# A two-layer decoder: the attention loop laid out in five rounds, with the operand stacks passed through DRAM

## The chip, the cores and the metric

The kernel runs on one core of a Trainium2 chip. The metric is the time of one execution on the device, in microseconds. TensorE (PE) multiplies matrices, VectorE (DVE), ScalarE (ACT) and GpSimd (POOL) compute elementwise, and SyncE (SP) issues nearly all DMAs here. Engines wait for each other by semaphores, and each runs its own instructions in the order in which they are written.

## The reference, cut to what matters

Six blocks are added to x (4 batches, 512 tokens, 128 channels) in turn. The change touches the first one:

```python
x = x + _L0_attn_ref(_layernorm(x, axis=-1), ...)   # 16 heads of 8 channels, causal
# k_eff, v_eff: products of the small weights
q_lat = jnp.einsum('bhtd,hdl->bhtl', q, k_eff)
attn = jnp.einsum('bhtl,bsl->bhts', q_lat, c_kv) / math.sqrt(hs)
attn = jnp.where(causal_mask[None, None], -jnp.inf, attn)
attn = jax.nn.softmax(attn, axis=-1)
ctx = jnp.einsum('bhts,bsl->bhtl', attn, c_kv)
y = jnp.einsum('bhtl,hld->bhtd', ctx, v_eff).transpose(0, 2, 1, 3).reshape(B, T, C)
```

Behind it come a cross attention on a short context, a feed-forward block with mixed experts, a gated recurrence with a feed-forward part, a second context block and one expert with a final norm.

## The kernel before

**Groups.** Attention is done in 16 groups, G = 4b + g, of four heads each. A group's score matrix is causal, so its 4 x (512 + 384 + 256 + 128) columns are cut into five units of 1024 columns (`segments`). It is computed twice: a score unit (`s_unit`, here Q(G,u)) has queries on partitions, and Vector takes the negated row maxima of it (`maxima`); a transposed unit (`t_unit`, K(G,u)) has keys on partitions and already subtracts the maximum, Scalar exponentiates it into `probs`, GpSimd masks its diagonal tiles (`causal`), and `values` multiplies it with the values, in four pieces on bank 7. `max_rows` transposes the maxima and puts them as four more rows under the queries. `tokens_first` transposes the group's values back and `divide` normalises them into y.

**Stacks.** Queries and keys are each split into a high and a low part (`qk_hi`, `qk_lo`). The operands qm and km stack three products (high times high, low times high, high times low) along the partitions, 96 rows, with km zero in the rows of other heads. A stack is put together by 15 DMAs out of the parts: `key_plane` issues 4 DMAs of 16 KB for each of three planes, `query_plane` one of 128 KB. There are three buffers (`NSTACK`); the buffer of G is free when all K of G-3 are done.

**PSUM.** Three slots of two banks hold units of both kinds. A unit may start when the third unit before it has been read: for a score unit by Vector, for a transposed one by Scalar. Bank 6 takes the maxima's rows and the next batch's projections, bank 7 values and tokens.

**Order.** TensorE's order in a group is the tuple `TURNS` (line 78): two Q units of G+1 ahead of K(G,0), then mostly in turn, with K(G,3) and K(G,4) side by side at the end. Behind the ten units stand the values of the same group: one piece, then `max_rows` of G+1, then two pieces; the last one follows the first Q unit of the next group. The next batch's norm, q, k and v pieces stand in g = 1 and g = 2. The other engines' orders are written by hand to match. At the end of each batch GpSimd adds attention's y to x (`attention_sum`) and Vector takes its statistics (`attention_variance`), both in g = 0 of the following batch. SP loads the remaining weights (rw, 2.7 MB) in one DMA between stacks 1 and 2, and expert weights later, one DMA for each group from 3 to 10.

Behind the attention loop the rest is driven by tables (`TENSOR_STEPS` and the like), which the change leaves alone.

## Time and profile before

| | |
|---|---|
| median of 3 runs | 451.04 us (450.39 to 452.77) |
| the profiled execution's own time | 451.21 us |
| its span, first to last instruction | 449.3 us |
| mean granted TensorE clock | 0.946 of full speed |
| TensorE busy | 394.6 us, 88% |
| VectorE busy | 284.0 us, 63% |
| ScalarE busy | 212.3 us, 47% |
| GpSimd busy | 166.2 us, 37% |

A busy share is a mean over stages with different limits: the start and the loading up to 35.57 us, the attention loop up to about 232 us, and the other blocks behind it. What a change in one stage is worth is read from that stage. A row of a timeline gives where an instruction (or a run of equal ones, "x8") starts, how long it takes, and, in brackets, how long its engine had been idle and who released it. Matmuls overlap, so what one costs is read from the start of one to the start of the next. The clock is given as a share of 2.4 GHz: 1.00 or 0.50.

### The profile page before, as it was taken

Reading aid. Unit: us, or ns where it says so; the run is one execution under the profiler, and the core shown is the slowest. Engines: PE = TensorE matmul, PEld = TensorE weight load, DVE = VectorE, ACT = ScalarE, POOL = GpSimd, SP = SyncE. Lnnn points to the kernel's source line nnn. Section 1 sums busy time; section 2 is a strip of 40 time slices with the busy share of each in tenths; the row PEclk is TensorE's granted clock in tenths of the full one; section 3 lists DMA queues with packets and bytes.
Section 4 is the critical chain, followed back from the end, with each engine's and each line's share of the span. In section 5 each row is a group of like instructions: output and inputs, shape, how many; then the busy total and the mean of one; then the engine's idle time right before and its main releaser. Section 6 shows DMA issues by size and latency. Waiting matters only on the chain.

```text
span 449.3 us, 6596 instructions
## 1 busy us (share of the span) xinstructions
PE 394.6 (88%) x2398; PEld 247.3 (55%) x2398; DVE 284.0 (63%) x764; ACT 212.3 (47%) x279; POOL 166.2 (37%) x275
## 2 busy tenths in 40 slices
PE   6858499999999999999896999999977786999993
PEld 5635166656666556666554454566432453677463
DVE  6355176677666867676469544436408989898575
ACT  6224165655555555555571323225679755324520
POOL 9011022333123422332624110420280579467841
PEclk8888689999999999999997999999998968999998
DMA  2048432444444412221000000000000000000002
GB/s 85 15 89 297 118 77 54 101 101 102 95 98 101 93 24 53 54 55 43 1 1 0 0 2 1 1 1 0 0 1 1 0 1 0 1 0 2 0 25 70
DMA packets 14151, 19.82 MB, mean 44 GB/s; under 512 B 2779, under 2 KB 7131, under 8 KB 13992
## 3 DMA queue, kind: packets, MB, share of 16 engines
q1 hardware_dynamic: 13976, 19.21, 18.0%
q8 instruction: 19, 0.31, 0.3%
q10 hardware_dynamic: 144, 0.20, 0.2%
q14 instruction: 12, 0.10, 0.1%
HBM read 8.91 MB, written 1.05 MB: 22 GB/s over the span
## 4 chain that ended last, share of the span: by engine, by line
PE 55%; DVE 18%; ACT 7%; POOL 7%; SPq 7%; issue 4%; DMA 1%; POOLq 0%; DVEq 0%; ACTq 0%
PE ps L1277 15%; PE ps L1285 8%; PE ps L1157 7%; PE ps L1134 5%; SPq L233 5%; DVE negmax L669 5%; PE ps L1115 4%; PE ps L1296 3%; DVE negmax L672 3%; POOL rstd L369 2%; PE ps L1142 2%; PE ps L1166 2%; DVE stats L726 1%; DVE y L686 1%; PE ps L1365 1%
## 5 line engine op out<-in xcount | busy, mean ns | idle before, releaser
L539 ACT ACTIVATE probs<-ps 128x1024 f32<-128x1024 f32 x80 | 80.3, 1023 | 49.1 <-PE ps L1134 47.9
L1115 PE MATMUL ps<-km,qm 128*128 128x512 f32 (+3 forms) x256 | 70.9, 377 | 13.3 <-DMA km<-qk_lo 8.3
L669 DVE TENSOR_REDUCE negmax<-ps 128x2 f32<-128x1024 f32 x32 | 39.2, 1224 | 60.2 <-PE ps L1120 59.7
L349 POOL TENSOR_SCALAR_AFFINE_SELECT probs<-probs 128x256 f32<-128x256 f32 (+1 forms) x80 | 36.5, 457 | 105.1 <-ACT probs L539 104.8
L1134 PE MATMUL ps<-qm,km 128*128 128x512 f32 (+3 forms) x256 | 58.4, 349 | 4.7 <-DVE negmax L673 3.5
L1115 PEld LDWEIGHTS ps<-km,qm 128*128 128x128 f32 x256 | 45.8, 203 | 29.4 <-issue 18.9
L1277 PE MATMUL ps<-tiles,rw 128*128 128x512 f32 x96 | 47.5, 638 | 6.2 <-ACT tiles L570 6.2
L1157 PE MATMUL ps<-probs,vx 128*32 128x256 f32 (+3 forms) x512 | 44.8, 445 | 1.6 <-POOL probs L349 1.6
L1134 PEld LDWEIGHTS ps<-qm,km 128*128 128x128 f32 x256 | 37.9, 192 | 10.2 <-DVE negmax L673 7.0
L1277 PE MATMUL ps<-xc,rw 128*128 128x512 f32 x64 | 31.6, 645 | 5.3 <-ACT hid L604 5.3
L570 ACT ACTIVATE tiles<-ps 128x512 f32<-128x512 f32 x21 | 12.4, 595 | 46.6 <-PE ps L1166 46.6
L1277 PEld LDWEIGHTS ps<-tiles,rw 128*128 128x128 f32 x96 | 17.6, 200 | 29.8 <-issue 14.1
L1285 PE MATMUL ps<-rw,hid 128*128 128x128 f32 x256 | 30.8, 276 | 2.7 <-DVE hid L960 1.1
L1285 PEld LDWEIGHTS ps<-rw,hid 128*128 128x128 f32 x256 | 29.8, 192 | 6.1 <-DVE hid L960 1.9
L672 DVE TENSOR_REDUCE negmax<-ps 128x2 f32<-128x768 f32 x32 | 30.4, 949 | 2.6 <-PE ps L1126 2.2
L736 DVE TENSOR_SCALAR tiles<-xs,meanvar,rstd 128x128 f32<-128x128 f32 x64 | 19.8, 373 | 16.3 <-POOL rstd L364 9.6
L558 ACT ACTIVATE av_sb<-ps 128x512 f32<-128x512 f32 x16 | 9.6, 598 | 38.1 <-PE ps L1157 38.1
L1126 PE MATMUL ps<-mask_b,ident_b 128*128 128x256 bf16 x96 | 27.4, 285 | 0.0
L941 DVE SCALAR_TENSOR_TENSOR xc<-ps,rw,xc 128x511 f32<-128x511 f32 (+2 forms) x24 | 18.0, 748 | 12.0 <-ACT xc L596 11.3
L347 POOL TENSOR_SCALAR_AFFINE_SELECT probs<-probs 128x256 f32<-128x256 f32 x32 | 13.0, 406 | 33.6 <-ACT probs L539 33.6
L369 POOL TENSOR_TENSOR rstd<-vareps,halfpow 128x4 f32<-128x4 f32 x24 | 24.4, 1017 | 2.0
L1277 PEld LDWEIGHTS ps<-xc,rw 128*128 128x128 f32 x64 | 12.8, 207 | 22.3 <-issue 15.3
(173 smaller groups left out, 683.7 us busy)
## 6 DMA issues: line engine op xcount, KB each, us to landing
qm<-qk_hi SPq DMA_DIRECT2D x32, 128.0 KB
tw_sb<-in_tw SPq DMA_DIRECT2D x8, 512.0 KB, 5.5
rw<-in_restw SPq DMA_DIRECT2D x1, 2658.0 KB, 10.2
km<-qk_hi SPq DMA_DIRECT2D x128, 16.0 KB
qm<-qk_lo SPq DMA_DIRECT2D x15, 128.0 KB
xs<-in_x SPq DMA_DIRECT2D x4, 256.0 KB, 3.0
out<-tiles SPq DMA_DIRECT2D x4, 256.0 KB, 2.3
km<-qk_lo SPq DMA_DIRECT2D x60, 16.0 KB
```

The costliest lines, as they stand in the source:

```text
L233: queue.dma_start(km[pl * PL + j * HS:pl * PL + (j + 1) * HS, n * HG + j, :].bitcast(F32), part.bitcast(F32)).then_inc(stack_ready[n], 16)
L349: pool.affine_select(out=v[:, :, 0:P], in_=v[:, :, 0:P], pattern=[[0, n], [1, P]], compare_op=ALU.is_ge, fill=0.0, base=0, channel_multipl ...
L369: last = pool.tensor_tensor(rstd[:, b, 0:NT], vareps[:, b, 0:NT], halfpow[:, 0:NT], ALU.pow)
L539: act.activation(probs[:, g % 2, u * UNIT:(u + 1) * UNIT].rearrange("p (a n) -> p a n", a=2), bank(2 * (LAST_SLOTS[u] if last and g == NG ...
L669: last = dve.tensor_reduce(neg[:, 2 * u:2 * u + 2, 3], s, AX.X, ALU.max, negate=True)
L672: dve.tensor_reduce(neg[:, j:j + 2, 2], s[:, :, 0:384], AX.X, ALU.max, negate=True)
L1115: pe.matmul(s[:, c:c + w], qm[:, n, 0, i * P:(i + 1) * P], km[:, n * HG + j, 0:w], start=(c % 512 == 0), stop=False)
L1126: last = pe.matmul(both, ident_b[:], mask_b[:], start=False, stop=True)
L1134: last = pe.matmul(s[:, c:c + w], km[:, n * HG + j, i * P:(i + 1) * P], qm[:, n, 1, T - w:T], start=True, stop=True)
L1157: last = pe.matmul(ps[j * VW:(j + 1) * VW, 7, T - w:T], vx[:, i, g * HG + j, :], probs[:, g % 2, u * UNIT + c:u * UNIT + c + w], start=(i ...
L1277: last = pe.matmul(bank(n), lhsT, rhs, start=(m == 0), stop=(m == len(products) - 1))
L1285: last = pe.matmul(bank(4 + b)[:, i * P:(i + 1) * P], lhsT, rhs, start=(m == 0), stop=(m == len(these) - 1))
```

## The change

- **The loop on TensorE** has five rounds per group. Round u holds Q(G+1,u), then K(G,u-1) (in round 0 the former group's K(G-1,4)), then a piece of the values of group G-1. `max_rows` of G stands in round 0, `tokens_first` of G-1 at the end. The values of a group thus come a group later. `score_units` derives the PSUM slots and what each unit waits for from that list. The next batch's norm and q pieces move to g = 0, its k and v pieces to g = 1.
- **Stacks** go through a DRAM tensor, `qk_stacks`, laid out by head, plane and channel. Six DMAs of 256 KB per batch write the parts; a stack is then read by one DMA for qm (both halves, 384 KB) and four of 48 KB for km.
- **Group 0's stack** is made on TensorE: selection matrices (`own_sel`, built on Scalar) times the high and the low part, copied by Scalar into qm and, times a column of ones for the own head's rows (`own_head`), by Vector into km.
- **Clears** move: qm and the third km buffer to Scalar, negmax to Vector.
- **Loads**: rw is cut into four DMAs behind stacks 3 to 6; the small ones follow stack 7, the expert weights stacks 8 to 11, two DMAs each.
- **Other orders**: `attention_sum` goes from g = 0 to g = 1, behind the mask of unit 2; `attention_variance` from behind the last maximum of g = 0 to behind the fourth of g = 1; `attention_stats` to g = 3; `divide` to the end of a group; the constants of later blocks move some groups back.

```diff
+def score_units():
+    units = [("queries", 0, u) for u in range(NU)]
+    for G in range(NGROUPS):
+        for u in range(NU):
+            if G < NGROUPS - 1:
+                units.append(("queries", G + 1, u))
+            if u > 0:
+                units.append(("keys", G, u - 1))
+            elif G > 0:
+                units.append(("keys", G - 1, NU - 1))
+    units.append(("keys", NGROUPS - 1, NU - 1))
+    slots, before, held = {}, {}, {}
+    for n, unit in enumerate(units):
+        at = LAST_SLOTS[unit[2]] if unit[:2] == ("keys", NGROUPS - 1) else n % 3
+        slots[unit], before[unit] = at, held.get(at)
+        held[at] = unit
+    return slots, before
...
+            def scratch_write(b, n, part, at):
+                places = scratch[b, n].rearrange("h (pl d) t -> pl h d t", pl=3)[at]
+                sp.dma_start(places, part[:, b % 2, n, :].bitcast(F32)).then_inc(S["scratch_written"], 16)
+            def key_parts(b):
+                sp.wait_ge(S["k_hi"], b + 1)
+                scratch_write(b, 1, qk_hi, 0)
+                scratch_write(b, 1, qk_hi, 1)
+                sp.wait_ge(S["k_lo"], b + 1)
+                scratch_write(b, 1, qk_lo, 2)
...
+                both = scratch[b, 0, g * HG:(g + 1) * HG].rearrange("h r t -> (h r) t")
+                sp.dma_start(qm[0:SH, n].bitcast(F32), both.unsqueeze(1).broadcast_to([SH, 2, T]))\
+                    .then_inc(stack_ready[n], 16)
+                of_head = SH // HG
+                for j in range(HG):
+                    sp.dma_start(km[of_head * j:of_head * (j + 1), n * HG + j, :].bitcast(F32), scratch[b, 1, g * HG + j])\
...
+            key_parts(0)
+            query_parts(0)
+            sp.wait_ge(S["scratch_written"], 96)
             stack(1)
+            stack(2)
             sp.dma_start(xs[:, 2], x_v[2]).then_inc(S["xs_loaded2"], 16)
-            sp.dma_start(xs[:, 3], x_v[3]).then_inc(S["xs_loaded3"], 16)
-            sp.dma_start(rw[:], restw).then_inc(S["restw_loaded"], 16)
-            sp.dma_start(ctxT_sb[:], ctxT).then_inc(S["ctx_loaded"], 16)
-            sp.dma_start(ctxn_sb[:], ctxn).then_inc(S["ctx_loaded"], 16)
-            sp.dma_start(gb2_sb[:], gb2row.broadcast_to([P, NE])).then_inc(S["restw_loaded"], 16)
-            sp.dma_start(rows[:], rowsw.broadcast_to([P, 3 * P])).then_inc(S["restw_loaded"], 16)
-            for G in range(2, B * NG):
+            for G in range(3, NGROUPS):
+                if G % NG == 0:
+                    query_parts(G // NG)
+                    key_parts(G // NG)
+                    sp.wait_ge(S["scratch_written"], 96 * (G // NG + 1))
                 stack(G)
-                if 3 <= G < 7:
-                    expert_weights(tw1_sb, tw1, G - 3)
-                elif 7 <= G < 11:
-                    expert_weights(tw2_sb, tw2, G - 7)
+                if G == 3:
+                    sp.dma_start(xs[:, 3], x_v[3]).then_inc(S["xs_loaded3"], 16)
+                    sp.dma_start(gb2_sb[:], gb2row.broadcast_to([P, NE])).then_inc(S["restw_loaded"], 16)
+                    rest_part(0)
+                elif G < 7:
+                    rest_part(G - 3)
+                elif G == 7:
+                    sp.dma_start(rows[:], rowsw.broadcast_to([P, 3 * P])).then_inc(S["restw_loaded"], 16)
+                    sp.dma_start(ctxT_sb[:], ctxT).then_inc(S["ctx_loaded"], 16)
+                    sp.dma_start(ctxn_sb[:], ctxn).then_inc(S["ctx_loaded"], 16)
+                elif G < 12:
+                    expert_weights(tw1_sb, tw1, G - 8)
+                    expert_weights(tw2_sb, tw2, G - 8)
...
+                    causal(G, g, u)
+                    if g == 1 and u == 2 and b > 0:
                         attention_sum(b - 1)
-                    if g == 0 and u == 3 and 0 < b < B - 1:
-                        attention_rstd(b + 1)
+                    if g == 3 and u == 3 and b + 2 < B:
+                        attention_rstd(b + 2)
+                    if g == 0 and u == 3 and b > 0:
+                        pool.wait_ge(S["av_psum"], G)
+                        value_operand(b)
...
+            for n, places in enumerate(OWN_PLACES):
+                blocks = own_sel[:, n].rearrange("p (j pl d) -> p j pl d", j=HG, pl=3)
+                for pl in places:
+                    act.activation(blocks[:, :, pl, :], own, ACT.Copy).then_inc(S["act_const"], 1)
...
+            for m in range(2):
+                act.activation(qm[0:SH, 0, m, :], ps[0:SH, 3, :], ACT.Copy).then_inc(S["own_queries"], 1)
             v_piece(0, 2)
+            key_rows(1)
+            clear(km[:, 2 * HG:].rearrange("p j (i t) -> p (j i) t", i=NT), HG * NT, km_cleared[2])
             key_rows(2)
...
+                if G > 0:
+                    exponentials(G - 1, NU - 1)
+                max_rows(G)
+                exponentials(G, 0)
+                if not last and g == 1:
+                    k_piece(b + 1, 6)
+                exponentials(G, 1)
+                if not last and g == 0:
+                    norm_piece(b + 1, 6)
+                exponentials(G, 2)
+                if not last and g == 0:
+                    q_piece(b + 1, 6)
+                if not last and g == 1:
+                    v_piece(b + 1, 6)
+                if G > 0:
+                    values_out(G - 1)
+                exponentials(G, 3)
             def context_gelu(b):
...
+                for j in range(HG):
+                    dve.tensor_scalar(km[0:SH, j, :], ps[0:SH, 4, :], own_head[0:SH, j:j + 1], None, ALU.mult)\
+                       .then_inc(S["own_keys"], 1)
...
-                    if g == 0 and u == 1 and b > 0:
-                        divide(b - 1, NG - 1)
-                    if g == 0 and u == 4 and b > 0:
+                    maxima(G + 1, u)
+                    if not last and (g, u) == (0, 0):
+                        attention_norm(b + 1)
+                    if not last and (g, u) == (0, 3):
+                        low_part(b + 1, 0, 6)
+                    if not last and (g, u) == (1, 1):
+                        low_part(b + 1, 1, 6)
+                    if (g, u) == (1, 3) and b > 0:
                         attention_variance(b - 1)
+                    if (g, u) == (3, 1) and b + 2 < B:
+                        attention_stats(b + 2)
                     later_weights(b, g, u)
...
+                if G > 0:
+                    divide(*divmod(G - 1, NG))
...
+            def own_stack(at, n, lhs):
+                high, low = qk_hi[:, 0, n, :], qk_lo[:, 0, n, :]
+                pe.wait_ge(S["qk"[n] + "_hi"], 1)
+                pe.matmul(ps[0:SH, at, :], own_sel[:, lhs], high, start=True, stop=False)
+                keep_warm(1)
+                pe.wait_ge(S["qk"[n] + "_lo"], 1)
+                pe.matmul(ps[0:SH, at, :], own_sel[:, lhs + 1], low, start=False, stop=True).then_inc(S["own_psum"], 1)
+            own_stack(4, 1, 2)
+            own_stack(3, 0, 0)
+            keep_warm(6)
...
+                s_unit(G + 1, 0)
+                if G > 0:
+                    t_unit(G - 1, NU - 1)
+                if not last and g == 1:
+                    pe.wait_ge(S["q_lo"], b + 2)
+                if not last and g == 2:
+                    pe.wait_ge(S["v_ready"], b + 2)
+                max_rows(G)
+                if G > 0:
+                    if g == 1:
+                        pe.wait_ge(S["vx_ready"], b + 1)
+                    values(G - 1, VALUE_TILES[0:1])
+                s_unit(G + 1, 1)
+                pe.wait_ge(S["rows_ready"], G + 1)
+                t_unit(G, 0)
+                if not last and g == 1:
+                    k_piece(b + 1, 6)
+                if G > 0:
+                    values(G - 1, VALUE_TILES[1:2])
+                s_unit(G + 1, 2)
+                t_unit(G, 1)
+                if not last and g == 0:
+                    norm_piece(b + 1, 6)
+                if G > 0:
+                    values(G - 1, VALUE_TILES[2:3])
+                s_unit(G + 1, 3)
+                t_unit(G, 2)
+                if G > 0:
+                    values(G - 1, VALUE_TILES[3:]).then_inc(S["av_psum"], 1)
+                if not last and g == 0:
+                    q_piece(b + 1, 6)
                 if not last and g == 1:
                     pe.wait_ge(S["k_lo"], b + 2)
-                if not last and g == 2:
-                    pe.wait_ge(S["v_ready"], b + 2)
-                max_rows(G + 1)
-                values(g, G, VALUE_TILES[1:3])
-            for G in range(B * NG):
+                    v_piece(b + 1, 6)
+                s_unit(G + 1, 4)
+                t_unit(G, 3)
+                if G > 0:
+                    tokens_first(G - 1)
```

TensorE's order in a group without pieces of the next batch, before, from the first piece of values of group 7 on. L1157 is a piece of values, L1142 the transposes of the maxima, L1115 with its mask L1120 the unit Q(G,0) or Q(G,1):

```order
L1157 MATMUL ps<-probs,vx 32x512 [waits sel_done,av_norm]
L1157 MATMUL ps<-probs,vx 32x512 x3
L1142 MATMUL ps<-aw,negmax 100x128 [waits max_done,v_ready]
L1142 MATMUL ps<-aw,negmax 100x128 x3
L1157 MATMUL ps<-probs,vx 32x384 [waits sel_done]
L1157 MATMUL ps<-probs,vx 32x384 x3
L1157 MATMUL ps<-probs,vx 32x128 [waits sel_done]
L1157 MATMUL ps<-probs,vx 32x128 x3
L1115 MATMUL ps<-km,qm 128x512 [waits stack_ready2,max_done]
L1120 MATMUL ps<-mask_b,ident_b 128x128
L1115 MATMUL ps<-km,qm 128x512
```

And after, L1230 being the transposes of the maxima, L1245 values, L1202 and L1207 Q, L1222 K:

```order
L1230 MATMUL ps<-aw,negmax 100x128 [waits max_done,v_ready]
L1230 MATMUL ps<-aw,negmax 100x128 x3
L1245 MATMUL ps<-probs,vx 32x512 [waits sel_done,av_norm]
L1245 MATMUL ps<-probs,vx 32x512 x3
L1202 MATMUL ps<-km,qm 128x512 [waits exp_done]
L1207 MATMUL ps<-mask_b,ident_b 128x128
L1202 MATMUL ps<-km,qm 128x512
L1207 MATMUL ps<-mask_b,ident_b 128x128
L1222 MATMUL ps<-qm,km 128x512 [waits max_done,rows_ready]
L1222 MATMUL ps<-qm,km 128x512
L1245 MATMUL ps<-probs,vx 32x384 [waits sel_done]
```

Two pieces of values that stood side by side (512 and then 384 and 128 columns, around the transposes) now stand apart, each between units.

Vector around the batch's statistics, before. L675 is the maximum of Q(G+1,4), L669 that of the next group's Q(.,0), `a_stats` the statistics:

```order
L675 TENSOR_REDUCE negmax<-ps 128x4 [waits s_psum]
L851 BN_STATS a_stats<-xs 128x6 [waits att_sum]
L851 BN_STATS a_stats<-xs 128x6 x3
L855 BN_AGGR sum_meanvar<-a_stats 128x2 [waits att_stats]
L855 BN_AGGR sum_meanvar<-a_stats 128x2 x3
L858 COPY meanvar<-sum_meanvar 128x8 [waits att_aggr]
L669 TENSOR_REDUCE negmax<-ps 128x2 [waits s_psum]
```

And after, where L730 and L731 are the maximum of Q(G+1,3) and L733 that of Q(G+1,4):

```order
L730 TENSOR_REDUCE negmax<-ps 128x2 [waits s_psum]
L731 TENSOR_REDUCE negmax<-ps 128x2
L922 BN_STATS a_stats<-xs 128x6 [waits att_sum]
L922 BN_STATS a_stats<-xs 128x6 x3
L926 BN_AGGR sum_meanvar<-a_stats 128x2 [waits att_stats]
L926 BN_AGGR sum_meanvar<-a_stats 128x2 x3
L929 COPY meanvar<-sum_meanvar 128x8 [waits att_aggr]
L733 TENSOR_REDUCE negmax<-ps 128x4 [waits s_psum]
```

The statistics moved from behind the last maximum of a group to ahead of it, one group later.

SP's queue for one stack with the load that follows it, before:

```order
L233 DMA km<-qk_hi 8x512 [waits k_hi,e_psum]
L233 DMA km<-qk_hi 8x512 x7
L224 DMA qm<-qk_hi 32x2x512 [waits q_hi]
L224 DMA qm<-qk_hi 32x2x512
L224 DMA qm<-qk_lo 32x2x512 [waits q_lo]
L233 DMA km<-qk_lo 8x512 [waits k_lo]
L233 DMA km<-qk_lo 8x512 x3
L286 DMA tw_sb<-in_tw 32x8x512
```

And after, from the batch's writes into the scratch on:

```order
L265 DMA qk_stacks<-qk_hi 16x8x512 [waits q_hi]
L265 DMA qk_stacks<-qk_hi 16x8x512
L265 DMA qk_stacks<-qk_lo 16x8x512 [waits q_lo]
L265 DMA qk_stacks<-qk_hi 16x8x512 [waits k_hi]
L265 DMA qk_stacks<-qk_hi 16x8x512
L265 DMA qk_stacks<-qk_lo 16x8x512 [waits k_lo]
L293 DMA qm<-qk_stacks 96x2x512 [waits e_psum,scratch_written]
L297 DMA km<-qk_stacks 24x512 x4
L303 DMA rw<-in_restw 128x1329
```

The fifteen DMAs of a stack became five; six per batch came ahead of the batch's first stack.

## Rows read from the trace of the kernel before

**Rows 1.** Busy time by stage; columns: stretch, length, engines busy, clock, DMA share, GB/s:
```profile
35.57:46.62 11.05, 11.03 (x70) 7.07 (x70) 6.25 (x7) 5.61 (x6) 2.99 (x7) 0.85 0.97 333
46.62:53.26 6.64, 0.00 (x0) 0.03 (x1) 0.00 (x0) 0.00 (x0) 0.00 (x0) 0.71 0.45 107
53.26:59.65 6.39, 6.39 (x26) 3.95 (x27) 4.12 (x11) 1.14 (x2) 0.00 (x0) 0.50 0.38 82
59.65:210.28 150.63, 145.31 (x1091) 93.48 (x1090) 102.52 (x234) 86.24 (x104) 46.78 (x101) 1.00 0.36 76
210.28:228.72 18.44, 16.03 (x127) 11.19 (x123) 11.31 (x30) 10.89 (x13) 9.15 (x20) 1.00 0.00 1
228.72:449.30 220.58, 193.00 (x979) 113.38 (x978) 143.16 (x446) 95.95 (x135) 94.74 (x130) 0.94 0.02 6
```

**Rows 2.** Timeline of the start: start us, us, engine, line, operation [idle before]:
```profile
7.64 1.80 POOL L321 MEMSET vx<- 128x2048 f32 x1
7.73 1.86 DVE L652 TENSOR_SCALAR a_xn<-xs,meanvar,rstd 128x128 f32<-128x128 f32 x2 [1.55 <-POOL rstd L331]
...
16.06 0.60 ACT L501 ACTIVATE qk_hi<-ps 128x512 fp32r<-128x512 f32 x1 [1.78 <-PE ps L1096]
...
16.77 1.48 DVE L660 TENSOR_TENSOR qk_lo<-ps,qk_hi 128x512 fp32r<-128x512 f32 x2 [3.17 <-ACT qk_hi L501]
...
25.50 0.80 PE L1115 MATMUL ps<-km,qm 128*128 128x512 f32 x1 [5.04 <-DMA qm<-qk_hi]
...
27.20 2.49 DVE L669 TENSOR_REDUCE negmax<-ps 128x2 f32<-128x1024 f32 x2 [8.90 <-PE ps L1120]
...
32.00 1.21 DVE L675 TENSOR_REDUCE negmax<-ps 128x4 f32<-128x1024 f32 x1
```

**Rows 3.** Timeline, TensorE's wait for the stack of group 2:
```profile
53.26 0.77 PE L1115 MATMUL ps<-km,qm 128*128 128x512 f32 x1 [6.64 <-DMA km<-qk_lo]
```

**Rows 4.** Timeline of TensorE in one plain group, 207.70 to 218.42 us:
```profile
207.70 1.07 PE L1157 MATMUL ps<-probs,vx 128*32 128x512 f32 x8
...
213.74 0.28 PE L1126 MATMUL ps<-mask_b,ident_b 128*128 128x256 bf16 x1
213.78 0.48 PE L1115 MATMUL ps<-km,qm 128*128 128x384 f32 x2
...
215.49 0.28 PE L1126 MATMUL ps<-mask_b,ident_b 128*128 128x256 bf16 x1
215.83 0.80 PE L1134 MATMUL ps<-qm,km 128*128 128x384 f32 x4
...
218.42 0.64 PE L1157 MATMUL ps<-probs,vx 128*32 128x512 f32 x4
```

**Rows 5.** Timeline around the batch sum and its variance, batch 3:
```profile
194.43 1.02 ACT L539 ACTIVATE probs<-ps 128x1024 f32<-128x1024 f32 x1 [0.75 <-PE ps L1134]
...
195.52 0.41 POOL L347 TENSOR_SCALAR_AFFINE_SELECT probs<-probs 128x256 f32<-128x256 f32 x1 [1.37 <-ACT probs L539]
...
195.88 0.41 POOL L349 TENSOR_SCALAR_AFFINE_SELECT probs<-probs 128x256 f32<-128x256 f32 x1
...
196.25 1.28 POOL L378 TENSOR_TENSOR xs<-xs,y 128x512 f32<-128x512 f32 x1
...
197.56 0.87 DVE L851 BATCH_NORM_STATS2 a_stats<-xs 128x6 f32<-128x128 f32 x4 [1.14 <-POOL xs L378]
...
198.88 0.17 DVE L858 COPY meanvar<-sum_meanvar 128x8 f32<-128x8 f32 x1
```

**Rows 6.** Timeline of TensorE behind the loop, and the stretch with its clock:
```profile
241.57 1.24 PE L1166 MATMUL ps<-aw,tiles 128*128 128x128 f32 x4 [2.89 <-DVE tiles L736]
...
240.56:247.38 6.82, 5.54 (x12) 2.82 (x13) 5.97 (x32) 1.97 (x4) 2.78 (x6) 0.50 0.00 0
```

**Rows 7.** DMA issues: count, KB each, median us from issue to landing:
```profile
rw<-in_restw SPq DMA_DIRECT2D x1, 2658.0 KB, 10.2
...
out<-tiles SPq DMA_DIRECT2D x4, 256.0 KB, 2.3
```

363 lines of the change are left out of this document (162 added, 201 removed).

## The prediction

> **What bounds the kernel now.** I read the stages first: busy time, granted clock and DMA share of each stretch [rows 1]. The reader is to see three different regimes. Up to 35.57 us the attention loop has not begun. From 59.65 to 210.28 TensorE is busy 145.3 of 150.6 us at full clock, so the steady loop is set by TensorE's instruction stream and its short waits. Between them lies a hole: nothing at all runs from 46.62 to 53.26, and the 6.4 us behind it run at half clock. I then read the timeline of the start [rows 2], the place where TensorE waits longest for a DMA [rows 3], one plain group on TensorE [rows 4], the chain Scalar, GpSimd, Vector around the batch sum [rows 5], what the clock did after gaps [rows 6] and how long DMAs take [rows 7]. I write Q(G,u) for score unit u of group G, K(G,u) for a transposed unit, V for a piece of values. The landmarks of before are Q(1,0) at 35.57, Q(2,0) at 53.26, Q(15,0) at 210.28, the first V of group 15 at 228.72, the end at 449.3.
>
> **The start, up to Q(1,0).** Before, the keys' copy starts at 16.06, Q(0,0) at 25.50 after 5.04 us of waiting for a DMA, and the five maxima run from 27.20 to 33.21 [rows 2]. After, group 0's stack comes from TensorE.
> - Ahead of the keys' copy: GpSimd no longer clears qm and negmax ahead of its first rstd (about 0.7 us earlier, Vector's own clears then being the later), and it clears nothing while Vector makes a_xn. Two of these take 1.86 us beside a clear of 1.80 [rows 2]; I take 0.35 each without it (an estimate: the variance of [rows 5] reads the same 128x128 tiles in 0.22 each), which frees 2.2 us over the four. The copy then starts at about 13.3. The other end is no gain from this: 15.4.
> - Own stack: the low parts are done 2.2 us after the copy starts (16.06 to 18.25, the same rows), 15.5; then TensorE's four selections; then four products of 96x512 out of PSUM on Vector. A 128x512 one is 0.74 there (1.48 for two), so 2.9, and Scalar's two copies at 0.6 run beside them: 18.3. The maxima, 6.0 us as before, end near 25.
> - Beside it, the trip through DRAM: six writes of 256 KB from about 14.0. At the 333 GB/s of rows 1 the 1.57 MB take 4.7 us; a write to DRAM lands in 2.3 us [rows 7]. Landed about 21. Then five issues at 0.5 (2.5) and a landing of about 2: stack 1 stands at 25.5. Q(1,0) waits for this. Bounds: 24.9 (the maxima's end), and 31 if the DMAs of a trip serialise.
>
> The Trainium skill, DMA: Bandwidth & Descriptors, Anatomy of one DMA, says that most of a DMA's fixed 2 us is the receipt of the write, heaviest where the target is HBM. The landing of the output writes, 2.3 us, agrees with it; by its fit (2.0 us and 436 GB/s) the writes would be down some 1.3 us sooner than I take.
>
> Q(1,0) comes at 25.5 instead of 35.57: **-10.1**.
>
> **Group 0.** Before Q(1,0) to Q(2,0) is 17.69 us, of which 6.64 is the wait for stack 2's last key DMA [rows 3], issued behind 2.7 MB of rw and the smaller loads, in a DMA share of 0.97 [rows 1]. After, the big weights come in quarters behind stacks 3 to 6, so this wait goes. What is late next is Vector: five maxima (1.22 to 1.37 each), four a_xn and a low part make 8.5 us in this group without values, and TensorE needs the first of it. With a dip of the clock behind the idle start I take 10.2: Q(2,0) at 35.7. **-7.5**.
>
> **The steady groups, Q(2,0) to Q(15,0), 13 of them.** Before 157.0 us (12.08 each).
> - TensorE's work. In the plain group from 207.70 to 218.42 (10.72 us) the step from a mask product to the next is 0.04 (213.74 to 213.78), but 0.34 where K(2) waits for a maximum (215.49 to 215.83) [rows 4]; with smaller ones I put the waits at 0.5, the work at 10.2. The array changes between full-width products and the 32-column pieces of values three times more per group now (four pieces alone, and the row transposes between two score units); I take 0.1 us for each, an estimate with bounds 0 and 0.2: +0.3. So 10.5 a group, 136.5 for 13 (bounds 133 and 140). The batch pieces (norm 0.6, q 0.9, k 0.9, v 0.9; three times, less the two in group 0) add 8.4.
> - Waits by the new order. K(u) needs the maxima of Q(u) and has K, V and the next Q ahead of it: 1.56 to 2.0 us, against 0.25 + 1.22 + 0.05 = 1.52 (1.60 where the maximum is two instructions). So the plain waits all but vanish: 0.5 in all. Around the low parts I take 0.45 twice and 0.1, around the two blocks of statistics (1.3 us between two maxima) 0.6 each, for constants 0.6, and 0.9 of catching up in group 1. Sum 4.3.
> - **The batch sum is the term against the change.** Before, the variance stood behind the last maximum of g=0, where Vector was idle 3 us anyway (even so it waits 1.14 for the sum, [rows 5]). Now it stands behind the maximum of Q(3) in g=1 and ahead of that of Q(4), while GpSimd adds only after it has masked K(2), which TensorE issues after Q(3). From the end of Q(3): K(2) 0.62 and latency to 0.82, exp 1.02, two selects 0.84 [rows 5], sum 1.28, so 4.05; statistics 0.87, aggregate and copy 0.62: 5.55; the maximum of Q(4) 1.22: 6.8. TensorE reaches K(4) at 0.62 + V 0.62 + v piece 0.93 + Q(4) 0.70 + K(3) 0.62 + tokens 0.52 + Q(0) 0.72 = 4.7, or 3.8 in the last batch. It waits 2.1, 2.1 and 3.0: 7.2. At most another 1 us each, at least nothing if GpSimd runs ahead, which nothing in the order allows.
> - The clock. Before, the gap of 6.64 us and the gap of 2.89 us were each met by a stretch at 1.2 GHz (clock 0.50), the second of 6.8 us [rows 1, 6]. For these three waits I take two such stretches of 3.4 us, each costing half: 3.4. Bounds 0 and 10.
>
> 136.5 + 8.4 + 4.3 + 7.2 + 3.4 = 159.8: Q(15,0) at 195.5. **+2.8** against before.
>
> **The end.** Group 14 is 10.5. The last one has Scalar's exponentials, three transposes and the divide of group 14 between the second and third tokens' copy ahead of the first V(15): 9.7. So 215.7, against 228.72; this stretch is 20.2 instead of 18.44, **+1.8**. Behind it the program is the same, 220.6 us.
>
> Sum: -10.1 - 7.5 + 2.8 + 1.8 = -13.0. The profiled execution took 451.21 (1.9 over its span; the median of the runs is 451.04), so 438.2; I say **438**. SP's queue, 15 DMAs and 10 us of issue per group before, falls to 5 DMAs, with 6 writes per batch; it hides nothing now and will not be late.
>
> **Rivals.**
> 1. The batch sum costs nothing and the clock stays up: -10.6, **427.5**. For it: long stretches of rows 1 at full clock. Against it: the order of the three engines above. 0.15.
> 2. The trip through DRAM is slow: Q(1,0) at 31 and a dip behind the gap, +6: **444**. For it: writes and reads in series, 11 DMAs; against it, 333 GB/s was had. 0.15.
> 3. Vector is short of time in every round, since its 7 to 9 us of 10.5 now fall in rounds with 0.1 us of slack: 0.5 a group, +6.5: **444.5**. For it: the waits on maxima of before. 0.10.
> 4. Slower. A stack lands later than its group can wait. It is released by K(4) of three groups earlier, 1.3 us into a group, and has 9.2 us; from there on every microsecond counts 14 times. Issue 2.5 and landing 3 leave 3.7 us. If the trip took 10.7 us, behind a MB of expert weights each time, it would be +21: **459**. Against it: rw's 2.7 MB landed in 10.2 us [rows 7], so one MB costs about 4, before the next stack is issued at all. 0.05.
> 5. My forecast, 431 to 445 by itself: 0.55.
>
> **Numbers.** Range 426 to 446. From no change this kernel's timing can tell about 0.5%, 2.3 us. Faster by more: 0.94; within: 0.02; slower: 0.04.
>
> **What would show it.** Right: Q(0,0) near 18, Q(1,0) between 25 and 27 waiting for a DMA; no stretch without work at 47; plain groups of 10.4 to 10.7 us with waits under 0.1; three waits of TensorE of 2 to 3 us for the last maximum, in groups 5, 9 and 13, Vector idle there before the batch statistics until GpSimd's sum; half clock beside some of them. Wrong: Q(1,0) after 29; DMA waits at the start of groups; plain groups over 11 us; a stretch behind the first V(15) that differs from 220.6 by more than 3 us.

## The result, and the profile after

The changed kernel takes 435.91 us (median of 4 runs, 431.08 to 437.08), the kernel before 451.62 in the same comparison: ratio 0.9625, interval 0.9577 to 0.9672. The forecast was 438. The profiled execution took 437.08, with a span of 435.3. Of all executions in this document one fell in a slower state (445.67 us, of the kernel "the weights early") and is left out of its median and ratio.

The stages of the profiled execution come first. The columns are stretch, length, busy time of PE, PEld, DVE, ACT and POOL, clock, DMA share, GB/s. The first four stretches are the program from Q(1,0) on, cut at Q(2,0), Q(15,0) and the first V of group 15; they answer to the six of [rows 1], whose first two make up the first stretch here and whose next two the second. The last three are a wait and two stretches of low clock.

```profile
27.88:38.34 10.46, 10.46 (x49) 7.86 (x49) 6.39 (x11) 4.75 (x6) 1.59 (x4) 0.70 0.16 40
38.34:189.83 151.49, 146.63 (x1110) 90.33 (x1109) 104.09 (x227) 86.58 (x104) 45.67 (x101) 0.99 0.48 134
189.83:214.08 24.25, 21.26 (x157) 12.42 (x155) 16.17 (x47) 13.68 (x16) 12.10 (x25) 0.93 0.00 1
214.08:435.30 221.22, 192.19 (x978) 114.18 (x978) 142.37 (x444) 95.79 (x135) 94.16 (x128) 0.94 0.02 6
97.62:99.47 1.85, 0.00 (x2) 0.00 (x1) 1.81 (x7) 0.00 (x0) 0.65 (x2) 1.00 0.00 0
146.85:150.26 3.41, 3.38 (x16) 1.84 (x16) 1.98 (x8) 1.61 (x2) 0.64 (x1) 0.50 0.31 94
194.63:198.05 3.42, 3.42 (x14) 1.15 (x14) 0.60 (x1) 1.23 (x2) 0.64 (x1) 0.50 0.00 0
```

Set beside the forecast, stage by stage:

| stage | before | forecast | after |
|---|---|---|---|
| to Q(1,0) | 35.57 | 25.5 | 27.88 |
| Q(1,0) to Q(2,0) | 17.69 | 10.2 | 10.46 |
| Q(2,0) to Q(15,0) | 157.0 | 159.8 | 151.5 |
| Q(15,0) to first V(15) | 18.4 | 20.2 | 24.25 |
| behind it | 220.6 | 220.6 | 221.2 |

Of the 14.0 us between the two spans, 7.7 come from the start and 7.2 from group 0. Everything from Q(2,0) to the first V(15) takes 175.7 us after and 175.5 before. The five-round loop itself, the largest part of the edit, brought nothing in this kernel. It even lost some 3 us: before, this stretch began with 6.4 us at half clock behind the wait for stack 2 [rows 1], worth about 3.2 us (an estimate: half of it), and those went with the order of the loads, not with the rounds. What takes back the rounds' gain is three waits and the half clock behind two of them. The waits are seen in TensorE's waits of the changed kernel from 14 to 215 us (total, times, longest), against 8.3 and 5.0 us for DMAs before:

```profile
PE ps L1222 <- DVE negmax L733: 7.0, 4, 2.7
PE ps L1202 <- DMA km<-qk_stacks: 4.4, 1, 4.4
```

The first row holds four waits of K(4) for the maximum of Q(4): 0.59 for group 0's, and 1.85, 1.84 and 2.74 in groups 5, 9 and 13. How the last one arises is read from the timeline of batch 3 ("..." marks rows left out):

```profile
188.76 0.41 POOL L384 TENSOR_SCALAR_AFFINE_SELECT probs<-probs 128x256 f32<-128x256 f32 x1 [1.39 <-ACT probs L583]
...
189.49 1.28 POOL L415 TENSOR_TENSOR xs<-xs,y 128x512 f32<-128x512 f32 x1
...
190.80 0.87 DVE L922 BATCH_NORM_STATS2 a_stats<-xs 128x6 f32<-128x128 f32 x4 [2.37 <-POOL xs L415]
...
192.20 1.22 DVE L733 TENSOR_REDUCE negmax<-ps 128x4 f32<-128x1024 f32 x1
...
193.47 0.74 PE L1222 MATMUL ps<-qm,km 128*128 128x256 f32 x4 [2.74 <-DVE negmax L733]
```

Vector stands idle for 2.37 us for GpSimd's sum, while the unit whose maximum is due stands finished in PSUM; behind the sum come 1.4 us of statistics, then the maximum (1.22), then TensorE. The row answers to [rows 5], where the same statistics waited 1.14 us and nobody waited for them.

The start, in the timeline of the changed kernel:

```profile
14.77 0.60 ACT L549 ACTIVATE qk_hi<-ps 128x512 fp32r<-128x512 f32 x1 [1.53 <-PE ps L1171]
...
17.20 2.72 DVE L772 TENSOR_SCALAR km<-ps,own_head 96x512 fp32r<-96x512 f32 x4 [0.26 <-PE ps L1286]
...
18.62 0.63 SPq L265 DMA_DIRECT2D qk_stacks<-qk_lo  x1
...
19.02 0.49 PE L1202 MATMUL ps<-km,qm 128*128 128x512 f32 x1
...
22.38 0.34 SPq L293 DMA_DIRECT2D qm<-qk_stacks  x1
...
22.77 1.64 SPq L297 DMA_DIRECT2D km<-qk_stacks  x4
...
24.72 1.22 DVE L733 TENSOR_REDUCE negmax<-ps 128x4 f32<-128x1024 f32 x1
...
27.88 0.76 PE L1202 MATMUL ps<-km,qm 128*128 128x512 f32 x1 [4.43 <-DMA km<-qk_stacks]
```

Against [rows 2], Q(0,0) comes at 19.02 instead of 25.50, the last maximum ends at 25.94 instead of 33.21, and now the trip through DRAM is late: the last write is issued by 19.25, all six have landed at 22.38, stack 1's last issue ends at 24.41, and Q(1,0) starts 3.5 us after that.

### The profile page after: what moved, and what is told of

Read it like the earlier page. It is cut to its first block, busy times and chain, and to the rows that moved or that the text cites. A ratio compares the mean times of both kernels' runs of the same rounds, so it can differ in the third digit from the quotient of the medians.

```text
span 435.3 us, 6446 instructions
## 1 busy us (share of the span) xinstructions
PE 392.8 (90%) x2394; PEld 242.5 (56%) x2394; DVE 287.2 (66%) x770; ACT 219.2 (50%) x289; POOL 161.0 (37%) x274
## 4 chain that ended last, share of the span: by engine, by line
PE 72%; DVE 9%; ACT 8%; POOL 5%; issue 2%; DMA 2%; SPq 1%; POOLq 0%; DVEq 0%; ACTq 0%
PE ps L1380 16%; PE ps L1245 10%; PE ps L1202 10%; PE ps L1388 9%; PE ps L1222 9%; PE ps L1399 3%; PE ps L1213 2%; PE ps L1140 2%; PE ps L1230 2%; DVE negmax L733 2%; PE ps L1254 1%; POOL rstd L406 1%; ACT probs L583 1%; DVE stats L797 1%; PE ps L1468 1%
## 5 line engine op out<-in xcount | busy, mean ns | idle before, releaser
L583 ACT ACTIVATE probs<-ps 128x1024 f32<-128x1024 f32 x80 | 81.8, 1024 | 75.2 <-PE ps L1222 75.0
L1202 PE MATMUL ps<-km,qm 128*128 128x512 f32 (+3 forms) x256 | 71.1, 377 | 4.5 <-DMA km<-qk_stacks 4.4
L1222 PE MATMUL ps<-qm,km 128*128 128x512 f32 (+3 forms) x256 | 60.3, 347 | 7.2 <-DVE negmax L733 7.0
L1202 PEld LDWEIGHTS ps<-km,qm 128*128 128x128 f32 x256 | 43.4, 198 | 35.1 <-issue 22.7
L1380 PE MATMUL ps<-tiles,rw 128*128 128x512 f32 x96 | 46.0, 620 | 6.2 <-ACT tiles L628 6.2
L1245 PE MATMUL ps<-probs,vx 128*32 128x256 f32 (+3 forms) x512 | 49.3, 457 | 0.6 <-POOL vx L374 0.4
L1222 PEld LDWEIGHTS ps<-qm,km 128*128 128x128 f32 x256 | 38.7, 197 | 9.8 <-DVE negmax L733 7.9
L730 DVE TENSOR_REDUCE negmax<-ps 128x2 f32<-128x768 f32 x32 | 30.6, 955 | 14.4 <-PE ps L1213 13.9
L1388 PE MATMUL ps<-rw,hid 128*128 128x128 f32 x256 | 32.5, 285 | 4.2 <-DVE hid L1035 2.6
L1388 PEld LDWEIGHTS ps<-rw,hid 128*128 128x128 f32 x256 | 31.4, 200 | 7.5 <-DVE hid L1035 3.4
L1016 DVE SCALAR_TENSOR_TENSOR xc<-ps,rw,xc 128x511 f32<-128x511 f32 (+2 forms) x24 | 18.0, 749 | 12.0 <-ACT xc L654 11.3
L733 DVE TENSOR_REDUCE negmax<-ps 128x4 f32<-128x1024 f32 x16 | 19.5, 1220 | 6.3 <-PE ps L1213 6.3
```

The costliest lines, as they stand in the source:

```text
L583: act.activation(probs[:, G % 2, u * UNIT:(u + 1) * UNIT].rearrange("p (a n) -> p a n", a=2), bank(2 * slots["keys", G, u], 2), ACT.Exp, s ...
L730: dve.tensor_reduce(neg[:, j:j + 2, 2], s[:, :, 0:384], AX.X, ALU.max, negate=True)
L733: last = dve.tensor_reduce(neg[:, :, 1], s.rearrange("p a (h n) -> p (a h) n", h=2), AX.X, ALU.max, negate=True)
L1202: pe.matmul(s[:, c:c + w], qm[:, n, 0, i * P:(i + 1) * P], km[:, n * HG + j, 0:w], start=(c % 512 == 0), stop=False)
L1222: last = pe.matmul(s[:, c:c + w], km[:, n * HG + j, i * P:(i + 1) * P], qm[:, n, 1, T - w:T], start=True, stop=True)
L1245: last = pe.matmul(ps[j * VW:(j + 1) * VW, 7, T - w:T], vx[:, i, g * HG + j, :], probs[:, g % 2, u * UNIT + c:u * UNIT + c + w], start=(i ...
```

## The experiments

Eleven kernels ran. I give their medians beside the kernel before of the same comparison (451.7, 452.2 and 452.4 in the three), with the ratio to it and the interval of that ratio. The start of this kernel varies between profiled executions by up to 4.3 us (last section), so a difference between two medians holds some of that. I therefore also read the profiled executions, one of each kernel, from the keys' copy to the end of the span: 433.2 before, 420.5 after.

**The statistics behind the maximum of Q(4).**

```diff
-                    if (g, u) == (1, 3) and b > 0:
+                    if (g, u) == (1, 4) and b > 0:
                         attention_variance(b - 1)
```

> The changed kernel (435.9) with the batch statistics behind the maximum of Q(4) in g=1 instead of ahead of it. Theory (the statistics hold that maximum back, and TensorE waits 1.85, 1.85 and 2.74 us for it): these three waits go, but the statistics and the divide now stand ahead of the next maximum, Q(0) of the following group, for which K(0) waits 1.5 us or less: 3 to 5 us gained, 431 to 433. Rival (Vector has to catch the time up wherever it stands): no gain, 436.

Measured: 429.02 us (ratio to before 0.9496, 0.946 to 0.9532), 6.9 us below the changed kernel. TensorE's waits from 30 to 207 us:

```profile
PE ps L1245 <- DVE y L744: 2.6, 3, 1.3
PE ps L1222 <- DVE negmax L733: 0.6, 1, 0.6
```

The waits for the maximum are gone but for group 0's. What is late instead is not the maximum of the next unit, as I expected, but the divide behind the statistics, for which the first V waits 0.65, 0.65 and 1.33 us. No stretch at half clock is left between 34 and 218 us. The theory of the statistics' place holds, and the rival (the time is lost wherever they stand) falls. The gain was larger than I had expected: 8.5 us from the keys' copy on (412.0), 3.4 of it by these two stretches.

**The sum earlier.**

```diff
-                    if g == 1 and u == 2 and b > 0:
+                    if g == 1 and u == 0 and b > 0:
                         attention_sum(b - 1)
```

> The changed kernel with GpSimd's batch sum behind the mask of unit 0 in g=1 instead of unit 2; Vector's order unchanged. Theory (Vector idles 2.4 us for GpSimd's sum, and that idle time is what TensorE waits for): waits fall to about 0.5 us each, and the two stretches at half clock behind them go too: 5 to 7.5 us gained, 428.5 to 431. Rival (the statistics themselves, 1.42 us, are too long for a round with 0.7 us of slack): waits of 1.0 to 1.5 stay, 434.

Measured: 427.81 us (0.9469, 0.9419 to 0.9519). TensorE's waits from 30 to 203 us:

```profile
PE ps L1222 <- DVE negmax L733: 0.9, 2, 0.6
...
PE ps L1222 <- DVE negmax L727: 0.2, 1, 0.2
```

The first row still holds the 0.6 of group 0. Of the 6.4 us of the three waits, 0.3 are left, and 0.2 stand ahead of another maximum. So Vector's idle time for GpSimd was the cost; the statistics alone, in the same place, hardly show. My 0.5 us each for them was too much. From the keys' copy on it takes 409.2 us, 11.3 less than the changed kernel.

**The statistics in three parts as well.**

```diff
-                    if (g, u) == (1, 3) and b > 0:
-                        attention_variance(b - 1)
+                    if g == 1 and u > 1 and b > 0:
+                        attention_variance(b - 1, u - 2)   # tiles 0 and 1; tiles 2 and 3; the rest
```

> As the kernel with the early sum, and the statistics in three parts: two tiles behind the maximum of Q(2), two behind Q(3), aggregation and copy behind Q(4). Theory: no wait of TensorE is left there and the clock stays up, 6.4 + 2.6 us gained, 427. Rival (half clock comes from something other than these waits): the waits go, the two stretches at half clock stay, 430.

Measured: 425.53 us (0.9421, 0.9381 to 0.9462). Its waits from 14 to 200 us, and its stages cut at Q(1,0), in group 1's first round and at the first V(15):

```profile
PE ps L1206 <- DMA km<-qk_stacks: 3.9, 1, 3.9
PE ps L1226 <- DVE negmax L733: 0.6, 1, 0.6
...
24.65:34.50 9.85, 9.71 (x51) 7.04 (x51) 6.66 (x12) 4.89 (x7) 1.59 (x4) 0.83 0.19 46
34.50:199.72 165.22, 163.80 (x1262) 101.16 (x1261) 119.81 (x273) 100.20 (x119) 58.07 (x125) 1.00 0.44 123
199.72:421.00 221.28, 193.33 (x978) 113.80 (x978) 142.34 (x444) 95.84 (x135) 94.22 (x128) 0.95 0.02 6
```

TensorE works 163.8 of 165.2 us at full clock: the loop is now its instruction stream. From the keys' copy on it takes 409.0 us, 11.5 less than the changed kernel, and only 0.2 less than with the early sum alone: the parts themselves show no gain, and the 2.3 us between the two medians are within what the start varies.

By stages, 10.2 of the 11.5 us lie between Q(2,0) (34.16 here) and the first V(15). The waits, 6.4, and half of the two stretches of 3.4 us at half clock, 3.4, make 9.8 of them. In group 0, where the stretch at half clock was 3.4 us long here and 6.8 in the changed kernel, 0.95 came back, and some 0.5 ahead of Q(1,0). The rival (half clock stays where it was) falls. From Q(2,0) to the first V(15) this kernel takes 165.6 us and the kernel before 175.5, of which about 3.2 are the half clock behind stack 2. So once nothing in them waits, the five rounds with what moved along with them are worth some 6.7 us (an estimate: the difference of 9.9 less these 3.2).

**A second queue for the writes.** The kernel with the sum early and the statistics in parts, and:

```diff
+            act.wait_ge(S["q_hi"], 1)
+            for at in (0, 2):
+                act.dma_start(scratch[0, 0].rearrange("h (pl d) t -> pl h d t", pl=3)[at],
+                              qk_hi[:, 0, 0, :].bitcast(F32)).then_inc(S["scratch_written"], 16)
```

> As the kernel with the early sum and the statistics in parts, and at the start Scalar's queue issues two of the six writes into DRAM (those of the queries' high part), beside SP's four. Theory (the trip through DRAM sets Q(1,0), and its issue, 3.9 us from 15.4, sets the trip): the last write is issued 1.2 us earlier, Q(1,0) at 26.7 instead of 27.9, 1.2 us less than the kernel without it, 426. Rival (the bytes set the landing, not the issue): no difference, 427.

Measured: 426.19 us (0.9452, 0.9424 to 0.948): no gain. In both kernels the keys' copy starts at 12.0 (12.01 and 12.02). SP's queue with one queue for the writes:

```profile
15.88 0.61 SPq L265 DMA_DIRECT2D qk_stacks<-qk_lo  x1
19.79 0.34 SPq L293 DMA_DIRECT2D qm<-qk_stacks  x1
```

and with two:

```profile
13.93 1.35 SPq L265 DMA_DIRECT2D qk_stacks<-qk_lo  x2
19.90 0.34 SPq L294 DMA_DIRECT2D qm<-qk_stacks  x1
```

The last write is issued 1.2 us sooner (15.28 against 16.49) and all have landed no sooner. From the copy on both take 409.0. The issue does not set the landing: the theory falls. The Trainium skill, DMA: Bandwidth & Descriptors, Issuing engines are not separate DMA queues, says that issuing from several engines saves the time of issue alone; this trace agrees, and here that time was not what the wait was for.

**Group 1's heads first.** The same kernel without the second queue; in batch 0 the writes come in two sets:

```diff
-            key_parts(0)
-            query_parts(0)
-            sp.wait_ge(S["scratch_written"], 96)
-            stack(1)
+            first_parts(HG, 2 * HG)        # six writes of 64 KB
+            sp.wait_ge(S["scratch_written"], 96)
+            stack(1)
+            first_parts(2 * HG, NH)        # six of 128 KB
+            sp.wait_ge(S["scratch_written"], 192)
             stack(2)
```

> The kernel with the early sum and the statistics in parts (425.5), and in batch 0 the six writes into DRAM cut in two: first the four heads of group 1 (64 KB each), then stack 1, then the eight heads of groups 2 and 3, then stack 2. Theory (the bytes of the writes set the landing, since a second queue for their issue brought nothing: stack 1 was issued 7.8 us after the keys' copy with one queue and 7.9 with two): a quarter of the bytes land within 3 us of the last issue, stack 1 is issued 6.5 to 7 us after the keys' copy instead of 7.8, Q(1,0) comes 11.5 us behind the copy instead of 12.6: 424.5. Rival (the receipt of a write sets the landing, whatever its size): 7.5 to 7.8 us, no gain.

Measured: 424.47 us (0.9371, 0.9334 to 0.9408), 1.1 us below the kernel without it and within the intervals. In its profiled execution the copy starts at 16.03:

```profile
20.01 0.58 SPq L265 DMA_DIRECT2D qk_stacks<-qk_lo  x1
22.66 0.34 SPq L306 DMA_DIRECT2D qm<-qk_stacks  x1
```

Stack 1 is issued 6.6 us after the copy instead of 7.8, 2.1 us after the last write's issue instead of 3.3. Q(1,0) comes 11.6 us behind the copy (27.66) instead of 12.6, and from the copy on it takes 407.8 us instead of 409.0. The bytes are part of the landing, as expected; what makes up the 2.1 us that remain is not shown.

**Work in the wait.** The kernel with the early sum and the parts:

```diff
+                if G == 0:
+                    keep_warm(28)
                 s_unit(G + 1, 0)
```

> The same kernel (425.5) with 28 products whose result nobody reads ahead of Q(1,0), 3.1 us at full clock, in the 4.0 us in which TensorE waits for stack 1. Theory (the half clock from 24.7 to 28.1 follows the wait, and work in it keeps the clock up): the stretch behind the wait is gone, first row transposes to the next ones 10.3 us as before or less, 1.7 us gained, 424. Rival (the stretches fall where they fall): a stretch at half clock stays near there, no gain.

Measured: 426.8 us (0.9433, 0.9408 to 0.9457), 1.3 slower, as from the copy on (410.3 against 409.0). I had misread the helper: one `keep_warm` is two rows of the trace, so the stretch was 6.2 us long and Q(1,0) waited for it. Its two windows, the warm products and the group behind them:

```profile
23.43:29.60 6.17, 6.17 (x59) 6.17 (x57) 2.63 (x4) 3.21 (x5) 0.00 (x0) 1.00 0.86 230
29.60:39.70 10.10, 8.86 (x55) 6.41 (x53) 7.46 (x12) 5.73 (x7) 1.59 (x4) 1.00 0.01 3
```

Group 0 runs at full clock, where every kernel whose TensorE stood still there had a stretch at 0.50. So work in the wait keeps the clock up, but there was too much of it.

**Both, with 12 of them.**

> Both edits, with 12 such products (1.3 us) instead of 28. By the theories of the two: 1 and up to 1.7 us gained, 423 to 424.5; by both rivals 425.5.

Measured: 423.38 us (0.9367, 0.9338 to 0.9397), the lowest of all, though its interval overlaps that of group 1's heads alone. Its stages from Q(1,0) on, cut as above:

```profile
24.43:34.90 10.47, 8.88 (x56) 6.39 (x54) 7.72 (x13) 6.42 (x9) 1.85 (x5) 1.00 0.49 143
34.90:198.97 164.07, 163.24 (x1261) 100.87 (x1260) 118.88 (x272) 99.31 (x118) 57.86 (x125) 1.00 0.44 124
```

Q(1,0) starts as the 2.6 us of warm products end, so stack 1 had landed by then, and the clock stays up to 210 us. From the keys' copy on it takes 406.9 us against 409.0. Most of that is stack 1, which is in place by 11.1 us behind the copy instead of 12.6. Group 0 itself is no shorter, 10.28 us from its row transposes to the next ones against 10.27: what the full clock saves there goes into a wait of 0.9 us for a maximum and one of 0.7 for stack 2. The up to 1.7 us that I expected from the warm products did not come.

**The weights early.** The changed kernel, with rw as before:

```diff
             stack(1)
-            stack(2)
             sp.dma_start(xs[:, 2], x_v[2]).then_inc(S["xs_loaded2"], 16)
+            sp.dma_start(xs[:, 3], x_v[3]).then_inc(S["xs_loaded3"], 16)
+            sp.dma_start(rw[:], restw).then_inc(S["restw_loaded"], 16)
+            stack(2)
```

> The changed kernel with rw in one DMA of 2.7 MB, and x's batch 3, between stacks 1 and 2, where the kernel before has them. Theory (the hole of 6.6 us came from the order of the loads and from 15 DMAs per stack together; with 5 DMAs a stack still lands in time behind rw): rw issued near 25.5 and landed by 36, stack 2 behind it at 37.5 to 39 against Q(2,0) at 38.3: 0 to 1 us lost, 436 to 437. Rival (the order of the loads alone made the hole): Q(2,0) waits 4 to 7 us, and a stretch at half clock behind it: 440 to 445.

Measured: 440.74 us (0.9761, 0.9672 to 0.9849), 4.8 slower than the changed kernel. From the keys' copy on the difference is 2.4 us (422.9 against 420.5). My theory, that five DMAs would slip in behind rw in time, falls. SP's queue and TensorE:

```profile
26.91 0.50 SPq L315 DMA_DIRECT2D rw<-in_restw  x1
27.50 0.38 SPq L293 DMA_DIRECT2D qm<-qk_stacks  x1
27.92 3.12 SPq L297 DMA_DIRECT2D km<-qk_stacks  x4
...
42.44 0.77 PE L1202 MATMUL ps<-km,qm 128*128 128x512 f32 x1 [3.88 <-DMA km<-qk_stacks]
```

Stack 2 is issued by 31.04 and lands 11.4 us later, behind rw, which here took 14.0 us from issue to landing. The wait is 3.88, and from 41.12 to 47.95 the clock is at 0.50. Q(1,0) to Q(2,0) takes 14.50 us, 4.0 more than in the changed kernel. The time from the copy on rose by less, because Q(1,0) comes 11.95 us behind the copy instead of 13.11, and 0.6 us less passes behind the first V(15). Behind the three waits for the batch sum, which are all there, only the first has a stretch at half clock here (105.98 to 109.39). With five DMAs per stack in place, the order of the loads alone brings a wait for stack 2 back.

**The weights late, in the kernel before.** rw in quarters behind stacks 2 to 5, the small loads behind stack 2:

```diff
-            sp.dma_start(rw[:], restw).then_inc(S["restw_loaded"], 16)
             for G in range(2, B * NG):
                 stack(G)
+                if G < 6:
+                    rest_part(G - 2)
```

> The kernel before (451.0) with rw in quarters behind stacks 2 to 5 and the small loads behind stack 2, stacks still of 15 DMAs out of SBUF. Theory (order of the loads): stack 2 is issued 3.5 us earlier and nothing is ahead of it in the engines' queues; landed near 47.3, the wait of 6.6 us falls to 0.7, some of the half clock behind it goes: 442 to 445. Rival (SP's issue, 11 us for a stack, holds it): only the 3.5 us come back, 447.5.

Measured: 444.95 us against 452.21 (0.9866, 0.9802 to 0.993), 7.3 gained. From the keys' copy on it takes 427.0 us, 6.2 less than the kernel before (433.2). TensorE's waits for the last of a stack's DMAs from 14 to 229 us:

```profile
PE ps L1121 <- DMA km<-qk_lo: 3.5, 2, 2.1
```

The wait for stack 2 is gone with the half clock behind it. Q(1,0) to Q(2,0) takes 10.95 us instead of 17.69, so the hole of [rows 3] came from the order of the loads. The longest in the row is new: 2.05 us at 85.00, for a stack that is issued behind a quarter of rw and an expert's weights. Moving the loads alone gives the kernel before nearly half of what the whole change gives.

**No stack of its own for group 0.** The changed kernel with stack 0 read from DRAM like the others; selections and copies out of PSUM left out.

> The changed kernel with group 0's stack through DRAM like all others; TensorE's selections and the copies out of PSUM are left out. Theory: Q(0,0) waits for six writes and a stack, as Q(1,0) does in the changed kernel, so near 28 instead of 19; the maxima end near 34.7, Q(1,0) near 33.5 to 34.7; 6 us lost, 442. Rival (the trip through DRAM hides the rest anyway, so that the own stack is worth little): 437.

Measured: 441.42 us (0.9767, 0.9697 to 0.9836), 5.5 slower than the changed kernel; expected 6. From the copy on the difference is 3.7 us (424.2). Its copy starts at 12.02, and:

```profile
24.58 0.76 PE L1197 MATMUL ps<-km,qm 128*128 128x512 f32 x1 [8.17 <-DMA km<-qk_stacks]
```

Q(0,0) comes 12.6 us behind the copy instead of 4.3. The first row transposes come 20.4 us behind it instead of 14.5, which is 5.9. Some of that comes back in the loop: the three waits for the batch sum are the same, 1.84, 1.84 and 2.73 (the fourth in the row is 0.59), but no stretch at half clock follows any of them. TensorE's waits from 14 to 213 us and the clock from 36 to 213:

```profile
PE ps L1217 <- DVE negmax L730: 7.0, 4, 2.7
...
36.00:213.00 177.00, 169.16 (x1294) 105.10 (x1297) 122.84 (x278) 103.67 (x123) 59.12 (x129) 1.00 0.41 115
```

**Stacks out of SBUF.** The changed kernel with the kernel before's 15 DMAs per stack (`key_plane`, `query_plane`) in place of the trip. Buffer 0 keeps rows of group 0's arrangement, so part of the scores differ; the amount of work is the same.

> The changed kernel without the trip through DRAM: each stack from 1 on is put together by 15 DMAs out of SBUF, as before. Theory (a stack is now free only 1.3 us into a group and has 9.2 us; 15 issues take 10.1 us and the last lands 2 us later): each group's first Q waits about 3 us for it, 13 times, 475; Q(1,0) comes at 28 to 30. Rival, the prediction's own sentence (SP's queue hides nothing): the loop keeps 10.4 us a group, 436.

Measured: 460.95 us (1.0205, 1.0145 to 1.0264), 25 slower than the changed kernel (22 from the copy on) and slower than before. TensorE's waits from 30 to 229 us, and SP's queue for one stack and the next:

```profile
PE ps L1222 <- DMA km<-qk_lo: 20.2, 12, 3.2
...
80.07 5.33 SPq L256 DMA_DIRECT2D km<-qk_hi  x8
85.44 1.32 SPq L247 DMA_DIRECT2D qm<-qk_hi  x2
86.81 0.59 SPq L247 DMA_DIRECT2D qm<-qk_lo  x1
87.44 2.74 SPq L256 DMA_DIRECT2D km<-qk_lo  x4
90.23 0.44 SPq L330 DMA_DIRECT2D rw<-in_restw  x1
93.14 5.32 SPq L256 DMA_DIRECT2D km<-qk_hi  x8
```

The loop has become a ring: 10.1 us of issue, 1.5 until Q(G,0) starts (91.67), 1.5 for it and K(4), which frees the next buffer (93.14). That makes 13.07 us a group, and a plain group of the changed kernel takes 10.40. I had expected 3 us for each of 13 groups; those with pieces of the next batch or a wait for the batch sum, 12.1 to 14.9 us in the changed kernel anyway, hide most of theirs. So this loop needs the trip through DRAM, or another way to fewer issues per stack, though the trip shows nowhere as a gain.

## Why the prediction was right

**Q(1,0), forecast 25.5, measured 27.88.** The copy came at 14.77 instead of 13.3 (+1.5, by the clock, see below). From copy to landed writes I had 7.7, measured 7.6. The issue took 2.0 instead of 2.5 (-0.5), the landing 3.5 instead of 2 (+1.5). The sum is the miss of 2.4. The copy's term is luck either way: with the same program up to there it came at 12.01 in one kernel and at 16.30 in another, so 13.3 could not be tested. Why the landing took longer is not shown. Stack 2 is issued right behind, and in that stretch the DMA engines are busy 0.86 of the time. But the same order gave 2.4 to 3.0 us in four other kernels (statistics behind Q(4), early sum, parts, second queue), and where something else follows stack 1 it was 2.0 (group 1's heads first), at most 2.1 (weights early) and at most 2.5 (heads and warm products). That fits the order as the cause, but the ranges nearly meet and no experiment moved it alone. By the fit of the Trainium skill that I had quoted (DMA: Bandwidth & Descriptors, Anatomy of one DMA) the writes would have been down some 1.3 us sooner than I took; they were not. The section gives that fit for DMAs issued by GpSimd, and these are SyncE's.

**Group 0, forecast 10.2, measured 10.46.** Right, with some 6 us at half clock in it (mean clock 0.70) that I had put at a dip. The experiments on the order of the loads, one in each kernel, show what the gain came from. Putting the old order back made this stretch 4.0 us longer, taking the new one alone made it 6.7 shorter.

**The batch sum, forecast 2.1, 2.1 and 3.0, measured 1.85, 1.84 and 2.74.** Right in mechanism and place, and shown by moving the sum (waits 6.4 to 0.3). One thing was drawn on the wrong side: the third wait and its stretch at half clock lie behind Q(15,0). Without them the steady groups were forecast at 155.1 and the end stretch at 24.9; measured are 151.5 and 24.25.

**The clock, forecast two stretches of 3.4 us, measured two** (146.85 and 194.63), behind two of the three waits. That it was two is luck. The same three waits were followed by one stretch in the kernel with the weights early and by none in the one without an own stack. What is shown is that the seven kernels without these waits have no such stretch between Q(2,0) and the first V(15). Why one wait of 1.85 us is followed by half clock and another is not stays open.

**The other waits of the steady groups, forecast 4.3, measured 1.15.** (0.59 for group 0's last maximum, 0.44 for GpSimd's value operand, the rest below 0.1 each.) This is the term that was mis-sized. (Its own parts add up to 4.2.) Low parts, constants, statistics of the norm and catching up cost next to nothing here. A plain group has 10.40 us instead of my 10.5 (-1.2 for 13 of them), and the pieces cost 9.3 instead of 8.4: 1.88 in group 1 (12.29 - 10.41), and for each of two batches 1.73 and 1.98 (the last from the kernel with the parts, 12.39 - 10.41, where no wait stands in that group). With the two waits of 1.85 for 2.1 these make -4.0; the stage came out 3.6 below the forecast, more than the start's +2.4.

**The total.** The profiled execution took 437.1 where 438.2 was computed. That is closer than the terms are: +2.4 at the start, +0.3 in group 0, -3.6 in the steady groups and -0.6 in the end stretch (the third wait counted where it lies), and +0.6 behind them cancel to about -1. The mechanism was right stage by stage; that the total came out so close is luck.

**The rivals.** Rival 1 (nothing lost for the batch sum) is what the repaired order gives: 425.5 measured, 427.5 computed. Rival 2 (the trip is slow, Q(1,0) at 31 and half clock behind the gap) came in part: Q(1,0) at 27.88, and 6.8 us at half clock from 27.38 on, yet the stretch to Q(2,0) was as forecast. Rival 3 (Vector short in every round) is excluded by the plain groups, which wait nowhere. Rival 4's window of 9.2 us is real: with 11.6 us for issue and landing it cost 25 us. My sentence that SP's queue hides nothing says too little of the new loop: there 15 DMAs would have been the bound.

## What to carry to other kernels

When work is re-ordered into rounds without slack, look for every instruction that waits for a third engine ahead of one that TensorE waits for; moving the producer two rounds earlier was worth 8 us by the medians, 11 from the keys' copy on, for a change of one number. A stage profile taken from a common event shows what a total hides: here a large loop change that at first paid for nothing, beside an order of loads that paid for nearly half. And a buffer's release, issue and landing form a ring whose length is compared with the group before the group is made shorter.
